# A decoder layer with a mixture of experts: turning the gated rows before the outputs in TensorE's expert loop

**Profile.** The page is one execution under the profiler, slowest core; times in us unless marked ns, Lnnn a source line. Parts: engine busy times, 40 slices in busy tenths (PEclk is TensorE's granted clock), DMA queues, the critical chain, the costliest instruction groups (busy, mean ns, idle before and its releaser), DMA issues.

```text
span 291.3 us, 5226 instructions
## 1 busy us (share of the span) xinstructions
PE 218.5 (75%) x1836; PEld 162.8 (56%) x1836; DVE 208.5 (72%) x668; ACT 96.4 (33%) x154; POOL 134.3 (46%) x182
## 2 busy tenths in 40 slices
PE   7883478497979877889775412296699999998991
PEld 3563367386659656767644302144357776764880
DVE  3699999979999999898885670744035454861696
ACT  1545530513335546357445012200002433433000
POOL 1820857636022330214777777777502566573000
PEclk9999589779999999999979955589599999999997
DMA  6607979596062999971315999997299999952995
GB/s 207 211 0 101 118 108 126 130 121 114 2 87 44 198 396 389 372 254 56 138 41 162 284 274 285 266 278 203 51 177 229 232 269 243 287 167 74 386 393 184
DMA packets 36890, 55.78 MB, mean 191 GB/s; under 512 B 6556, under 2 KB 26790, under 8 KB 36864
## 3 DMA queue, kind: packets, MB, share of 16 engines
q1 hardware_dynamic: 31680, 47.75, 64.5%
q10 hardware_dynamic: 768, 3.54, 5.9%
q0 software_dynamic: 4416, 4.15, 5.0%
HBM read 32.93 MB, written 25.17 MB: 199 GB/s over the span
## 4 chain that ended last, share of the span: by engine, by line
PE 20%; POOL 19%; DVE 10%; issue 10%; DMA 6%; ACT 2%; POOLq 0%; SPq 0%; ACTq 0%; DVEq 0%
POOL slot_rows L996 15%; PE unit L644 8%; PE proj L663 4%; PE unit L630 2%; DVE arena L1432 2%; DMA arena<-expert_rows 2%; DMA arena<-slot_rows 2%; DVE arena L1168 2%; PE outp L653 2%; DVE arena L1434 1%; POOL rstd L897 1%; DVE arena L1438 1%; DVE arena L1436 1%; DMA expert_rows<-arena 1%; DMA slot_rows<-rows,arena 1%
## 5 line engine op out<-in xcount | busy, mean ns | idle before, releaser
L996 POOL DMA_INDIRECT slot_rows<-rows,arena x48 | 47.6, 993 | 20.6 <-issue 12.3
L1018 POOL DMA_INDIRECT expert_rows<-arena x28 | 28.0, 999 | 28.8 <-ACT arena L870 24.9
L805 ACT ACTIVATE arena<-unit 128x1024 f32<-128x1024 f32 x24 | 24.6, 1024 | 39.3 <-PE unit L488 39.2
L1168 DVE TENSOR_REDUCE arena<-unit 128x4 f32<-128x1024 f32 (+1 forms) x24 | 28.9, 1212 | 3.6 <-PE unit L475 3.6
L1057 DVE MAX8 arena<-arena 128x8 f32<-128x256 f32 x80 | 30.6, 414 | 0.3
L488 PE MATMUL unit<-arena 128*128 128x256 bf16 (+1 forms) x128 | 29.2, 248 | 0.0
L1062 DVE MATCH_REPLACE8 arena<-arena 128x256 f32<-128x256 f32 x72 | 28.9, 408 | 0.0
L487 PE MATMUL unit<-arena,identb 128*128 128x128 bf16 x128 | 25.8, 223 | 0.0
L895 POOL TENSOR_SCALAR nmean<-mv 128x2 f32<-128x2 f32 x12 | 3.0, 250 | 45.8 <-DVE mv L1095 41.1
L486 PE MATMUL unit<-arena 96*128 96x128 bf16 (+1 forms) x96 | 22.3, 253 | 0.6 <-ACT arena L805 0.6
L475 PE MATMUL unit<-arena,identb 128*128 128x128 bf16 x128 | 19.9, 220 | 0.0
(11 more groups left out here) (221 smaller groups left out, 550.9 us busy)
## 6 DMA issues: line engine op xcount, KB each, us to landing
ring<-in_w_gu SPq DMA_DIRECT2D x16, 384.0 KB, 8.9
expert_rows<-blank SPq DMA_DIRECT2D x8, 768.0 KB, 9.5
arena<-in_w_gu SPq DMA_DIRECT2D x16, 384.0 KB, 15.4
arena<-expert_rows SPq DMA_DIRECT2D x7, 768.0 KB, 9.2
slot_rows<-blank SPq DMA_DIRECT2D x1, 4608.0 KB, 17.4
arena<-slot_rows ACTq DMA_DIRECT2D x12, 288.0 KB, 9.6
arena<-ring_dn SPq DMA_DIRECT2D x24, 128.0 KB, 4.4
ring_dn<-in_w_dn SPq DMA_DIRECT2D x16, 192.0 KB, 10.6
```

The source lines that it names most:

```text
L805: act_fn(prob[:, n, :], unit_at((key, b)), ACT.Exp, scale=D ** -0.5).then_inc(unit_free((key, b)), 1)
L996: pool.indirect_dma_start(out=slot_dram, out_offset=bass.IndirectOffsetOnAxis(ap=place[:, t, k:k + 1], axis=0), in_=rows[:, t, :], in_offs ...
L1018: pool.indirect_dma_start(out=z_dram, out_offset=bass.IndirectOffsetOnAxis(ap=rowi[:, p:p + 1], axis=0), in_=yrow[:, p % NY, :], in_offset ...
L1168: v.tensor_reduce(nmax[:, t, c * u:c * u + c], unit_at((key, b)).rearrange("p (h k) -> p h k", k=n), axis=AX, op=ALU.max, negate=True).the ...
```

**Timings so far.**

| what | before |
|---|---|
| median of 3 runs (lowest, highest) | 297.42 us (295.72, 298.35) |
| the profiled execution's own time | 293.05 us |
| its span | 291.3 us |
| PE busy | 218.5 us (75%) |
| DVE busy | 208.5 us (72%) |
| ACT busy | 96.4 us (33%) |
| POOL busy | 134.3 us (46%) |
| expert loop, about | 214.4 to 266.7 us |
| 228 to 244 us: PE busy, granted clock | 16.00 us, 1.00 |
| starts of the gate matmuls of two steps in a row | 232.89, 236.00 us |
| starts of the last four scatters on POOL (pairs 24 to 27) | 260.71, 261.99, 263.27, 264.55 us |
| idle of POOL before the scatter of pair 24, what ended it | 0.55 us, ACT L870 |
| read of the expert rows ends DVE's wait | 271.59 us |

**Computes.**

```python
x = x + attention(layernorm(x))
x = x + similarity_mixing(ctx_512, layernorm(x))
x = x + moe(layernorm(x))

# moe, T = 1024 rows here, E = 64 experts, H = 256, F = 96; 48 slots for each expert
scores = sigmoid(x @ gate_w)
topk_ids = grouped_topk(scores + bias, 6)
topk_w = 2.5 * scores[topk_ids] / sum(scores[topk_ids])
buf[expert, slot] = x[token]
h = silu(einsum('ech,ehf->ecf', buf, w_gate)) * einsum('ech,ehf->ecf', buf, w_up)
out = einsum('ecf,efh->ech', h, w_down)
y = segment_sum(out[expert, slot] * w, token)
return y + (silu(x @ ws_gate) * (x @ ws_up)) @ ws_down
```

**Patch.** In each step of the loop `hidden(n-2)` now stands ahead of `down(n-3)`, except in step n = NB - 1 = 17, whose `down` is that of pairs 26 and 27; there the order stays. Nothing else is changed, on TensorE or elsewhere.

```diff
                 if 0 <= n - 1 < NB:
                     gate_up(n - 1)
-                if 0 <= n - 3 < NB:
+                if n == NB - 1:
                     down(n - 3)
                 if 0 <= n - 2 < NB:
                     hidden(n - 2)
+                if 0 <= n - 3 < NB and n != NB - 1:
+                    down(n - 3)
```

**Effect.** Slower: a run takes 1.8% more time than it did.

| what | before | after |
|---|---|---|
| median of 10 runs (lowest, highest) | 295.21 us (292.54, 298.35) | 298.99 us (297.88, 301.13) |
| ratio, with its 95% interval | | 1.0179 (1.0133 to 1.0224) |
| the profiled execution's own time, its span | 293.05, 291.3 us | 300.91, 299.2 us |
| first token turn of the expert loop | 214.39 us | 217.18 us |
| start of the last scatter (pair 27), and from the first token turn | 264.55, 50.16 us | 271.98, 54.80 us |

The kernel became slower by 1.3 to 2.2%. The forecast of 2.95 us on 297.42 us (1.0%) was too small in size.

The account below looks back on a forecast made before the run. TensorE was taken to bound the expert loop; 13 longer steps give 2.5 us and the outputs of pairs 24 and 25 0.45 us, so 2.95 us on 297.42 us: forecast 300.3 us, range 297.0 to 301.8.

Parts of the forecast that it names:

- the growth of a step: In the expert loop on TensorE, one more passage each way was to lengthen a step by about 0.19 us, 3.11 to 3.30.
- gate matmuls to gated turns: On TensorE, eight gate matmuls followed by a turn take 0.80 us, followed by outputs 0.70 us: +0.10 us per step.
- gated turns to outputs: On TensorE, two gated turns followed by half-wide matmuls take 0.35 us, followed by token turns 0.26 us: +0.09 us per step.
- the outputs of pairs 24 and 25: After the 13 steps, these outputs also stand behind a gated turn: 0.35 us and 0.10 us for the passage, 0.45 us.
- the exception for pairs 26 and 27: At the loop's end, it saves nothing, because GpSimd scatters pairs 24 to 27 back to back once pair 24 is there.
- The strongest way to the other side: On TensorE, weights loaded ahead make passages cheap and 0.11 us behind the outputs goes, 14 times; time near 295.9 us.

**Why the prediction was right in direction and mechanism, and too small in size.**

The main cause of the slowdown: TensorE loses time whenever it passes between matmuls on column tiles of 64 (gate, up and the outputs, which are the multiplications by the down weights) and full-wide ones (the turns, that is the transposes, of tokens and of gated rows), and the change put four such passages into a step that had two. The step, read from TensorE's settled stretch at full clock in both kernels, grew from 3.11 to 3.41 us with the same instructions in it. Putting the token turns behind the gated turns, so that the gated turns stay ahead of the outputs but the passages are two again, brought the step back to 3.11 us and the time to 1.0006 of before (0.9966 to 1.0047). Leaving the gated turns where they were and splitting the token turns round the gate matmuls, so that only the passages became four, gave a step of 3.41 us and a time of 1.0148 of before (1.0082 to 1.0213). The changed kernel itself took 1.0179 (1.0133 to 1.0224).

The forecast was 300.3 us, and 298.99 us was measured. That the two are so near is partly luck: the forecast started from 297.42 us, where ten runs of the kernel before have a median of 295.21 us, and its growth of 2.95 us was too small, so that two errors cancelled in part. It gave the outcome that came, slower by over 1%, a chance of 0.43, and staying within 1% more, 0.50.

Point by point:

- The prediction held that TensorE sets the pace of the loop and that giving VectorE the turned rows earlier hides nothing. Right: TensorE is busy in 16.00 of 16.00 us of the settled stretch in both kernels, and its chain of waits there holds only its own work.
- It held that a passage between half-wide and full-wide work costs, and that the change adds one each way. Right, as the two reordered kernels show. That it is the width and not the transpose mode was shown too: with the gated turns as plain full-wide matmuls the passage stayed (gate matmuls to turn 1.45 us, the step 3.66 us), and with plain turns in two tiles of 64 columns it went (1.35 us, the step 3.34 us). In the second, 32 columns were turned twice and 32 left out of their place.
- It put the growth of a step at 0.19 us, one passage each way. This is the term that was mis-sized: it measured 0.30 us. The prediction counted 0.10 us for gate matmuls to gated turns (measured 0.10: 1.35 to 1.45) and 0.09 us for gated turns to outputs (measured 0.09 to 0.10: 0.35 or 0.36 in place of 0.26). But it took the outputs ahead of a turn for 0.97 us and the token turns ahead of the gate matmuls for 0.53 us in both orders, and they measured 1.01 and 0.59 us. A passage is paid on both of its sides: the group ahead of it takes 0.09 or 0.10 us longer up to the next start, and the group behind it starts with a bare weight load and takes 0.04 to 0.06 us longer. Before, the first output's weights were loaded 0.16 us ahead of its matmul behind the gate matmuls, and the first token turn's 0.11 us ahead behind the gated turns; after, both loads start together with their matmul. These two hidden loads were lost in the new order, and the sum left them out. The trace of the kernel before had one of the two prices, at the loop's start, where token turns stand behind gate matmuls: from this row to the gate matmuls at 216.69 us are 0.59 us.

```profile
216.10 0.66 PE L630 MATMUL unit<-identf,arena 128*128 128x128 f32 x4
```

- In the sum: 13 steps at 0.30 us are 3.9 us in place of 2.5, and with 0.45 us for the outputs of pairs 24 and 25 behind their gated turn, 4.35 us in place of 2.95. The traces show 4.64 us more from the first token turn to the last scatter, 0.22 us of it a wait for slot rows: 4.42 us, or 1.5% of the median. The ratio of 1.0179 means 5.3 us on 295.21 us, its interval 3.9 to 6.6 us.
- It held that the exception for pairs 26 and 27 saves nothing. The traces agree: GpSimd waits only for the output of pair 24 and then scatters four pairs about 1.28 us apart, in both kernels. A kernel without the exception was not run.
- The strongest way to the other side was that weights are loaded ahead in the new order too and that 0.11 us behind the outputs goes, so that the time falls to 295.9 us. The opposite was measured: the new order hides the first load of no group, and the outputs take 1.01 us up to the next turn, longer than the 0.97 us of the kernel before and not shorter by 0.11.

The Trainium skill, TensorEngine Tiling (Array Packing), in "Tiling Modes" under "Key Properties", says "Mode switching requires drain" and that this holds for a change of the tiling, not of the tile. The rows of both kernels in their settled stretch agree: every group that follows one of another tiling (column tiles of 64 or full-wide) begins with a bare weight load, 0.17 to 0.39 us of idle on the weight side ahead of it, and where the tiling stays the first load is hidden by 0.11 or 0.16 us. That a drain is what passes in between is the word of the Trainium skill; the rows show only the time.

The same page of the Trainium skill excludes transpose mode for fp32 together with column tiles, in "Gotcha 2: Feature Incompatibilities"; no run here tried it. Since the turns in transpose mode are full-wide, their mode could have been the price as well as their width. The plain full-wide turn, which paid the same 0.10 us behind the gate matmuls, shows that it is the width.

What stays open: how the 0.30 us of two passages divides between the engine's standing still and the bare loads. Starts in the trace give only the sum for each pair of neighbours.

**What to carry to other kernels.**

Where TensorE is saturated, put together what uses the same tiling, and count the passages between tilings in a step before moving anything: here one more passage each way added 0.30 us to a step of 3.11 us, and a different rotation, with the gated turns as early but no passage more, measured 1.0006 of the kernel before. When pricing a passage, look at the weight loads as well as the matmuls: whether a group's first load starts ahead of its first matmul or with it told here whether a passage was paid there.

**What the runs showed of the hardware that was not expected.**

- Column tiles of 64 and of 32 beside each other behaved as a change of tiling. Turning two pairs in tiles of 64 and 32 took 1.35 us up to the outputs, with a bare weight load at each change between them; in two tiles of 64 it took only 0.44 us, though these have more columns.
- TensorE's granted clock fell at the loop's start in three of the eight profiled executions. In these, TensorE had stood still for 1.61, 1.73 and 1.86 us before the first token turn, and then, from about 1 us after the first token turn on, the mean clock was 0.56 to 0.58 for over 3 us, mostly at the lower of its two levels (1.2 GHz). In the five others it had stood still for 0.20 to 1.22 us, the kernel before and the changed kernel among them, and the clock stayed at 1.00. Two executions of the kernel with the token turns behind the gated turns show the price: from the first token turn to the first gated turn took 4.58 us in one with the fall and 3.10 us in one without. How often this happens in executions that were not profiled, and so what it adds to the spread of some 2% between runs, is not shown.
